# One-hots by a scalar per partition in the last two passes, and a running sum whose idle operand lies in PSUM

### Which function is being tuned?

```python
norm = edge_weight * jax.lax.rsqrt(deg_out[src] * deg_in[dst] + EPS)
msg = xt[src] * norm[:, None]
agg = jax.ops.segment_sum(msg, dst, num_segments=n_nodes)      # layer 0, D = 256
...
mf = (x @ W_f.T)[row] * ew[:, None]
y_forward = jax.ops.segment_sum(mf, col, num_segments=n_nodes)   # layer 3, 128 columns
mb = (x @ W_b.T)[col] * ew[:, None]
y_backward = jax.ops.segment_sum(mb, row, num_segments=n_nodes)  # layer 3, 128 columns
```

### What was edited?

Three edits. In `four_one_hots`, one comparison over four tiles, with both operands broadcast from SBUF, becomes four comparisons of one tile each, with the tile's places as a scalar per partition; each signals by itself. In the first pass's `place_of_block`, the scan's second operand (which `bypass` ignores) is no longer the mask in SBUF but one zeroed PSUM column of bank 7, broadcast over the 840 elements. For that, the degree products of the first pass rotate through three PSUM banks and not four, which leaves bank 7 alone.

```diff
-                    mm = pe.matmul(bank[4 + v % 4][:, r * 4:r * 4 + 3], row_oh[:, ROW_BUF[v], r * P:(r + 1) * P],
+                    mm = pe.matmul(bank[4 + v % 3][:, r * 4:r * 4 + 3], row_oh[:, ROW_BUF[v], r * P:(r + 1) * P],
...
-            def place_of_block(b, kb, base):
+            def place_of_block(b, kb, base, beside=mask):
 
                 link(dve.tensor_scalar(mask, kb, iota[:, ds(b, 1)], None, ALU.is_equal))
-                link(dve.tensor_tensor_scan(scan_out, mask, mask, base[:, ds(b, 1)], ALU.add, ALU.bypass))
+                link(dve.tensor_tensor_scan(scan_out, mask, beside, base[:, ds(b, 1)], ALU.add, ALU.bypass))
                 apart(dve, S["waited"])
                 link(dve.copy_predicated(pos_f, mask.bitcast(I16), scan_out))
...
                     dve.wait_ge(S["mm"], o * RING + before_pass(k) + GROUP * (q + 1))
-                    dve.tensor_tensor(oh[:, GROUP * q:GROUP * (q + 1), :], iota[:, :].unsqueeze(1).to_broadcast([P, GROUP, P]),
-                                      loc[:, ds(o * RING + GROUP * q, GROUP)].unsqueeze(2).to_broadcast([P, GROUP, P]), ALU.is_equal).then_inc(S["one_hot"], GROUP)
+                    for u in range(GROUP * q, GROUP * (q + 1)):
+                        dve.tensor_scalar(oh[:, u, :], iota[:, :], loc[:, ds(o * RING + u, 1)], None, ALU.is_equal).then_inc(S["one_hot"], 1)
...
-                sums = bank[4 + v % 4][:, 0:4 * RING].rearrange("p (r w) -> p r w", w=4)[:, :, 0:3]
+                sums = bank[4 + v % 3][:, 0:4 * RING].rearrange("p (r w) -> p r w", w=4)[:, :, 0:3]
...
             def first_pass():
 
+                link(dve.memset(bank[7][:, D:D + 1], 0.0))
+                unused = bank[7][:, D:D + 1].to_broadcast([P, J])
...
-                        place_of_block(i * 3 + u // 16, src_kb, sm["base_s"])
+                        place_of_block(i * 3 + u // 16, src_kb, sm["base_s"], unused)
```

### What does the profiler show before the change?

One profiled execution on the slowest core, in us unless ns is written; L12 is line 12 of the kernel. 1 busy time (PEld: TensorE's weight loads), 2 busy tenths in 40 slices (PEclk: granted clock), 3 DMA queues, 4 the chain that ended last, 5 costly groups with the idle time before them and its releaser, 6 DMA issues. The chain is left out here.

```text
span 8406.0 us, 118151 instructions
## 1 busy us (share of the span) xinstructions
PE 5561.5 (66%) x23180; PEld 3818.6 (45%) x23181; DVE 4133.8 (49%) x9489; ACT 2205.3 (26%) x3649; POOL 4452.6 (53%) x4461
## 2 busy tenths in 40 slices
PE   5466666688888887976666666797555555555553
PEld 4344444356665655764444444454333333333332
DVE  8766666445555555965555555464222222222224
ACT  4121212146666662032222222243000100001001
POOL 0366666626666663015555555103666666666664
PEclk7566666699999998588888788897555555555555
DMA  2144433432222221332222222311221113111112
GB/s 82 43 110 107 110 107 109 107 103 82 83 83 83 84 80 29 116 127 72 74 72 74 75 71 74 77 34 41 57 56 50 45 46 45 46 46 45 46 46 63
DMA packets 309256, 608.59 MB, mean 72 GB/s; under 512 B 89530, under 2 KB 163590, under 8 KB 309064
## 3 DMA queue, kind: packets, MB, share of 16 engines
q0 software_dynamic: 184128, 466.71, 20.7%
q1 hardware_dynamic: 125064, 141.13, 5.5%
HBM read 563.79 MB, written 50.13 MB: 73 GB/s over the span
## 5 line engine op out<-in xcount | busy, mean ns | idle before, releaser
L892 PE MATMUL banks<-ring,oh 128*128 128x128 f32 x3520 | 1341.6, 493 | 1210.6 <-DMA ring<-fwd_table,stage_i 382.3
L892 PEld LDWEIGHTS banks<-ring,oh 128*128 128x128 f32 x3520 | 872.4, 312 | 1679.9 <-issue 1678.7
L1285 ACT ACTIVATE banks<-iota 128x1024 f32<-128x1024 f32 x442 | 454.0, 1027 | 2977.3 <-DVE acc L1952 1253.1
L636 POOL DMA_INDIRECT ring<-h_table,stage_i x880 | 881.1, 1001 | 633.8 <-issue 333.2
L636 POOL DMA_INDIRECT ring<-fwd_table,stage_i x880 | 864.9, 983 | 470.4 <-issue 286.4
L636 POOL DMA_INDIRECT ring<-bwd_table,stage_i x880 | 870.2, 989 | 398.0 <-issue 202.1
L1326 ACT ACTIVATE ring<-big 128x889 f16<-128x889 f16 x840 | 833.0, 1033 | 518.8 <-PE banks L981 400.0
L981 PE MATMUL banks<-ring,big 128*128 128x445 f16 (+1 forms) x3360 | 821.8, 368 | 137.1 <-ACT ring L1326 117.2
L1106 PE MATMUL banks<-big,oht 128*128 x2640 | 452.9, 336 | 454.6 <-ACT oht L1441 436.2
L666 POOL DMA_INDIRECT big<-x_and_degree,stage_i x536 | 552.5, 1031 | 342.6 <-issue 141.3
L929 PE MATMUL banks<-big,oh 128*128 128x256 f32 x1072 | 457.3, 587 | 326.0 <-DVE oh L1924 266.4
(11 more groups left out here) (447 smaller groups left out, 9019.5 us busy)
## 6 DMA issues: line engine op xcount, KB each, us to landing
big<-places_in_block SPq DMA_DIRECT2D x111, 256.0 KB
acc<-places_in_block SPq DMA_DIRECT2D x74, 384.0 KB
ring<-h_table,stage_i POOLq DMA_INDIRECT x880
ring<-fwd_table,stage_i POOLq DMA_INDIRECT x880
ring<-bwd_table,stage_i POOLq DMA_INDIRECT x880
big<-x_and_degree,stage_i POOLq DMA_INDIRECT x536
h_table<-hq SPq DMA_DIRECT2D x50, 128.0 KB, 1.7
x_table<-ring SPq DMA_DIRECT2D x25, 256.0 KB, 2.1
```

What stands on the lines that cost most here:

```text
L636: pool.indirect_dma_start(out=gbuf[:, u % RING, 0:width], out_offset=None, in_=table, in_offset=bass.IndirectOffsetOnAxis(ap=stage_i[:, v, ...
L892: pe.matmul(sums_by(h, P)[:, ds(slot, 1), :].rearrange("p a f -> p (a f)"), oh[:, u, :], gbuf[:, u, 0:P], start=False, stop=False, skip_gr ...
L1285: act.activation(sums_by(h, P), iota[:, :].unsqueeze(1).to_broadcast([P, 1024 // P, P]), ACT.Copy, scale=0.0).then_inc(S["sums_cleared"], 1)
```

### How fast was the old version?

| what | value |
|---|---|
| time, median of 3 runs | 8418.94 us (8411.13 to 8421.36) |
| the profiled execution: time, span | 8407.92 us, 8406.0 us |
| TensorE busy, share of span | 66% |
| VectorE busy | 49% |
| GpSimd busy | 53% |
| ScalarE busy | 26% |
| first pass | about 395 to 1,690 us, TensorE clock 0.66 of full over 0 to 1400 us |
| last two passes | about 5,796 to 8,340 us, clock 0.50 from 5900 us on |
| GpSimd idle before the gathers of the last two passes | 470.4 + 398.0 us |
| TensorE idle before L892 for L1933's one-hots, 5900 to 8300 us | 267.4 us in 104 waits |

### Did it help?

Change in run time: +0.25%.

| | before | after |
|---|---|---|
| median of 19 runs each | 8411.26 us | 8433.31 us |
| range | 8395.30 to 8424.03 us | 8419.78 to 8444.12 us |
| the profiled execution: time, span | 8407.92 us, 8406.0 us | 8424.64 us, 8422.6 us |

The ratio is 1.0025, with a 95% interval of 1.0018 to 1.0032. The forecast was 65 us less; the kernel takes 22 us more.

A forecast was written before the change was run, and what follows sets the result against it. GpSimd's gathers were taken to pace mostly both touched stages. Savings of 45 us (last passes) and 25 us (first pass), less 0 to 10 us for VectorE, made about 65 us less: 8,352 us, range 8,290 to 8,435.

The forecast's parts named there:

- Shorter gathers are worth 70 us: GpSimd's gathers, no longer lengthened by VectorE, save 45 us in the last passes and 25 us in the first.
- The first of four one-hots is ready 0.4 us sooner: Last passes: the first of four comparisons ends 0.4 us sooner, helping keep VectorE's extra cost to 0 to 10 us.
- VectorE has idle time, 0 to 10 us of its extra work lies on the path: Last passes: four comparisons add some 90 us to a mostly idle VectorE, 0 to 10 us of it on the path.
- slower if it comes with the instruction stream: Last passes: if VectorE's standstills come with its instructions, TensorE's 267 us wait doubles, about 8,570 us; slower had chance 0.18.
- Three banks for the degree products cost nothing: First pass: rotating the degree products through three PSUM banks adds no time.

### Why was the prediction wrong?

**The main cause.** The change makes the kernel 0.25% slower (22 us) because in the last two passes VectorE builds the one-hots of four tiles with four instructions where it used one, 440 times, each with its own register instruction for the address. Five kernels with four instructions ahead of TensorE's signal and the first pass untouched took 1.0018 to 1.0026 times the kernel before, every interval above 1: the changed one-hots alone (8432.48 us beside 8408.90), the same with a single signal, the same with the row of numbers in PSUM, four comparisons with two tensor operands, and the old comparison with three idle ones ahead of it. Three kernels with no such four are not told from the kernel before: the changed first pass alone, 1.0004 (0.9994 to 1.0015), one comparison with its row in PSUM, 1.0010 (0.9998 to 1.0022), and that comparison made twice, 0.9997 (0.9987 to 1.0007). Single intervals of the two sides overlap, so the cause rests on all eight together. On the one chip that ran both sides beside 8408.90 us, the medians with four instructions were 8432.48 and 8426.35 us, and with one 8412.78 and 8411.53 us.

**"Shorter gathers are worth 70 us": the step that failed.** The prediction counted 45 us of 58 for the last passes and 25 us of 55 for the first. The mechanism was right and its size was right: gathers of the last passes went from 0.983 and 0.989 us to 0.952 and 0.956, those of the first pass from 1.03 to 0.99. The inference that GpSimd therefore finishes earlier was wrong. With the lengthening removed from the last passes and nothing else changed, GpSimd was busy 68 us less there (1,666.8 against 1,735.1 us), idle 71 us more (939.1 against 868.4), and the kernel took the same time. The first pass behaved alike with the scan's idle operand in PSUM and nothing changed in the last passes: its gathers were 50 ns shorter in the larger group of them, GpSimd's wait for TensorE before that group rose from 135.4 to 184.7 us, and the kernel was level (1.0004). The prediction had multiplied gathers by 1.25 us, got 2,200 of 2,544 us, and called GpSimd the pace of the stage. But GpSimd was idle 868.4 us before these gathers; the 0.30 us that follow every gather make 528 us of it and the start of the passes 60.5 us, which leaves 280 us in which it waited for others. That time saved on a gather is spent at the next such stop is how I read these sums; no run shows it gather by gather. The measured worth is none in either half: the intervals leave at most 2 us in the last passes and 5 us in the first.

**"The first of four one-hots is ready 0.4 us sooner".** True and of no use. TensorE's wait in these passes is for `u + GROUP`, all four, before the first product of four. That is in the program, and I had read the signals and not the wait.

**"VectorE has idle time, 0 to 10 us of its extra work lies on the path".** VectorE does have it (it is busy 24% of these stretches before), and extra duration alone did not cost: with the one-hots 0.61 us later the time stayed. Yet the four instructions cost 15 to 24 us. The prediction priced them by their duration; what went with the loss was their number.

**The rival, "slower if it comes with the instruction stream", 8,570 us.** The prediction had noted that TensorE waits 267 us for one-hots and that behind some of these waits VectorE stands still for over 13 us, and said that four times as many comparisons double this if it comes with VectorE's instructions. The side was right, and VectorE's long waits did nearly double. Counted from the records, VectorE's waits of over 10 us ahead of the comparisons of the last passes were 28 in the kernel before and 50 after the change (336 and 597 us in sum); the two other kernels with one comparison on the faster chips had 34 and 39, and all six with four ahead of the signal 50 to 61. But these waits are hardly the path: all of VectorE's waits there together fell from 1,920 to 1,846 us, and the doubled comparison had 52 long ones and lost nothing. The size was wrong: TensorE's waits for one-hots went from 283.3 to 373.0 us, not to twice as much, and 22 us reached the end. The 8,570 us are not worked out in the prediction either; twice the 267 us that it names would be 267 us more than its 8,418.94 us, and not 151. The rival deserved more than the chance it had.

**The range.** The measured 8,433.31 us lie 2 us inside the stated 8,290 to 8,435 us. No term of the sum leads there, so this was luck.

**Three banks for the degree products cost nothing**: borne out, as far as the level time of the kernel with the changed first pass alone shows it.

**What stays open.** How the number of instructions becomes time is not settled. Register instructions for addresses and comparisons came together in every kernel with four instructions, and the doubled comparison added no register instruction, so the runs don't part the two. With the three idle comparisons behind the signal the kernel was at 1.0013 (0.9998 to 1.0027), which leaves open whether their place ahead of the signal matters. The doubled comparison was timed on a chip where no kernel with four instructions ahead of the signal ran; that delay alone is cheap rests beside it on the three kernels of one chip whose one-hots were ready after 0.88, 1.13 and 1.45 us and whose ratios differ by 0.0004.

### What carries over to other kernels?

When a trace shows engine A lengthened by engine B, look before counting the gain whether A also stops for others in the same stage; if it does, as here with some 280 us of stops, remove the lengthening alone and time it. Splitting one vector instruction into four to spare another engine is not always free even where the vector engine is idle three quarters of the time: here, at 440 places, it cost 0.2%. A wait that grows in the trace is not yet a cost: the doubled comparison had TensorE waiting 393.6 us for its one-hots, and the kernel took the same time.

### What did the runs show of the hardware that I had not expected?

In the last passes there are stretches in which TensorE's own register instructions, which mostly take 0.04 to 0.06 us otherwise, take about 0.70 us each, with their starts on a grid of 0.70 us. In one of them, from 6523.9 us of the kernel before, TensorE's records show products that end at 6521.7 and 6522.9 us (the profile models these ends), but the count of finished products that releases GpSimd comes at 6528.8 us, and the one that releases both GpSimd and VectorE at 6531.6 us. The timeline of that stretch, kernel before:

```profile
6528.91 0.79 PE L892 MATMUL banks<-ring,oh 128*128 128x128 f32 x2 [1.38 <-issue]
6529.61 0.94 POOL L636 DMA_INDIRECT ring<-fwd_table,stage_i  x1 [1.71 <-PE banks L892]
6531.75 0.69 DVE L1933 TENSOR_TENSOR oh<-iota,s_loc 128x512 f32<-128x512 f32 x1 [13.42 <-remote]
6532.36 1.22 DVE L1952 TENSOR_TENSOR acc<-banks,acc 128x1024 f32 x1
6532.41 0.94 POOL L636 DMA_INDIRECT ring<-fwd_table,stage_i  x1 [1.86 <-remote]
```

VectorE and GpSimd start within 0.7 us of each other, after idling 13.42 and 1.86 us. Of TensorE's some 4,610 register and branch instructions in these passes (loads of registers from memory left out), those that took 0.60 to 0.72 us were, counted from the records of each profiled execution:

```
one instruction ahead of the signal (3 kernels):    171  177  208    last passes 2534 to 2545 us
four ahead of the signal (6 kernels):               250 to 305       last passes 2554 to 2560 us
on the slower chip: compared twice 235, idle ones behind 184         last passes 2574, 2583 us
```

On the faster chips both the slow instructions and the time are higher in the kernels with four instructions, by one profiled execution of each kernel. On the slower chip the counts and the ratios do not order alike. So this is an observation beside the cause and not its explanation; what makes these instructions slow no run here tells.
